# Expert tiles of a routed FFN on one core: gate and up products formed transposed from staged weights, in place of a transpose of their product

## The chip, the cores and the metric

The kernel runs on one NeuronCore of a Trainium2 chip. The metric is device time in microseconds (us), the median of several executions. One further execution was taken with the profiler: it gives the page and the trace that are read here.

## What is computed

The input `x` has 8 sequences of 256 tokens with 128 channels, all float32. A layer norm and an attention with extra keys and values come first, then a layer norm and a feed-forward layer with 8 experts, of which every token uses 2:

```python
def ffn(gw, uw, dw):
    g = jnp.einsum('bsh,ih->bsi', x, gw)
    u = jnp.einsum('bsh,ih->bsi', x, uw)
    return jnp.einsum('bsi,hi->bsh', jax.nn.silu(g) * u, dw)
expert_out = jax.vmap(ffn)(gate_w, up_w, down_w)
output = jnp.einsum('ebsh,bse->bsh', expert_out, combine)
```

Here h is 128 (the channels), i is 512 (the hidden width of an expert), and `combine` holds the two routing weights of a token. The attention is the larger part of the program; the change touches only the loop over the experts' rows.

## The kernel before

The kernel has two stages, each a block with one hand-written program for each engine: `attend` (some 328 us) and `experts`. Engines are tied by semaphores only; what an engine does is done in the order in which its program is written.

`experts` first routes: for every token it finds the two experts, sorts the 4096 picks (2048 tokens, 2 experts each) by expert, and pads each expert's rows to whole tiles of 128 rows. That makes at most 39 tiles, called slots. `table` holds the expert number of each slot; it is computed on the chip, so an engine that needs the weights of slot j loads the number into a register (`value_load` of `table`) and addresses the weights by that register. All gate, up and down weights lie in SBUF from long before (`m.gate`, `m.up`, `down`).

Then the slot loop runs. `slots(step, n)` writes `step(i, r)` for j = 4i + r out in full on each engine, and `exists(i, r, shift)` says whether slot j + shift is one of the 39. A slot goes through these steps before the change:

- GpSimd (POOL) gathers its 128 rows of h from HBM to `x_in` by an indirect DMA (L867), three slots ahead.
- TensorE (PE) transposes them to `t_ps[0]`, called `xT_ps` (L1110); VectorE (DVE) copies that to `xT` (L1015), channels on partitions, rows along the free dimension.
- PE multiplies with `xT` as the stationary operand and the expert's gate weights, 512 columns, as the moving one, to `gate_ps` (L1118), then with the up weights to `up_ps` (L1121). Rows of the tile are on partitions.
- ScalarE (ACT) takes Silu of `gate_ps` to `silu` (L901), DVE multiplies `up_ps` by it to `hidden` (L1023).
- One step later PE transposes the four 128x128 parts of `hidden` to `at_ps` (L1138), and ACT copies them to `hiddenT` (L905): hidden units on partitions.
- Two steps later PE multiplies the four parts of `hiddenT`, stationary, with the expert's down weights, to `t_ps[1]`, called `y_ps` (L1130); DVE copies that to `y_out` (L1031), and POOL scatters the rows to `pick_outs` in HBM (L873).

So in step j PE does, in this order: gate and up of slot j, the transpose of x of slot j + 1, the down product of slot j - 2, the transposes of hidden of slot j - 1. `xT`, `silu`, `hiddenT`, `gate_ps`, `up_ps` and `at_ps` have two buffers, `xT_ps` and `y_ps` one each, `x_in` and `y_out` four.

When the last rows are in HBM, SyncE and ACT read both picks of every token back (L819), and ACT and DVE weigh and add them to x (L912, L1039, L1044). Around the loop PE also runs idle matmuls (L1055), identity by identity, whose results nobody reads.

A float32 matmul stands in the trace as two passes, each with a weight load (LDWEIGHTS, engine PEld) and a MATMUL; a transpose has one pass.

## Time and profile before

| | us |
|---|---|
| median of 3 runs | 521.59 (520.45 to 523.0) |
| the profiled execution | 525.17 |
| its span, first to last instruction | 523.4 |
| slot loop in it, first gate matmul to last store issued | 378.2 to 507.6 |
| PE busy, of the span | 487.7 (93%) |
| DVE / ACT / POOL busy | 350.1 / 295.0 / 166.9 |

Instructions of each engine are listed with their start and length from the profile; a bracket behind one says how long the engine was idle before it and which instruction of which engine released it. Times in the trace are counted from the start of the span. The ends of matmuls are modelled, so the distance between starts of matmuls tells more than their length.

### The profile page before, as it was taken

The numbers are of one execution on the slowest core, as the hardware profiler recorded it, in microseconds if no ns is written. First come the engines' busy times: TensorE is split into PE (matmuls) and PEld (weight loads), VectorE is DVE, ScalarE is ACT, GpSimd is POOL, SyncE is SP. The second block draws the span as 40 slices with busy tenths as digits, with TensorE's granted clock in tenths as the row PEclk, the third lists the DMA queues.
The fourth block names the chain that finished last, engine by engine and source line by source line (L and its number), as shares of the span: only waits on it lengthen the run. The fifth ranks groups of instructions, "written<-read, shape, count | busy, mean of one in ns | idle before, by whom it ended". The sixth has DMA issues, their size and how long they took to land. (4 is left out here: it accounts for less than half of the span.)

```text
span 523.4 us, 10666 instructions
## 1 busy us (share of the span) xinstructions
PE 487.7 (93%) x3748; PEld 311.0 (59%) x3748; DVE 350.1 (67%) x631; ACT 295.0 (56%) x598; POOL 166.9 (32%) x299
## 2 busy tenths in 40 slices
PE   7999999999999999999999997897989999999950
PEld 7755555555555555555555543796856666666640
DVE  7897897888888887987988840758433333333325
ACT  2257787787777877777777876211033333333313
POOL 7242402312312412312310000104336656666520
PEclk9999999999999999999999999868799999999995
DMA  7513134243342343322121100700111111111107
GB/s 195 132 33 98 42 103 115 65 124 92 88 132 65 94 122 88 92 74 65 41 73 46 40 3 0 219 25 0 20 22 47 42 41 45 42 42 41 36 28 238
DMA packets 27590, 38.09 MB, mean 73 GB/s; under 512 B 5572, under 2 KB 14404, under 8 KB 27540
## 3 DMA queue, kind: packets, MB, share of 16 engines
q1 hardware_dynamic: 22068, 29.74, 20.8%
q0 software_dynamic: 2496, 5.12, 3.6%
q10 hardware_dynamic: 2976, 2.56, 1.6%
q8 instruction: 32, 0.52, 0.4%
q14 instruction: 18, 0.15, 0.1%
HBM read 16.52 MB, written 4.65 MB: 40 GB/s over the span
## 5 line engine op out<-in xcount | busy, mean ns | idle before, releaser
L469 DVE TENSOR_REDUCE max_part<-max_ps 128x2 f32<-128x1024 f32 (+1 forms) x192 | 225.9, 1221 | 35.4 <-PE max_ps L567 28.6
L428 ACT ACTIVATE probs<-ring_ps 128x512 f32<-128x512 f32 x384 | 198.6, 603 | 48.2 <-PE ring_ps L590 45.0
L590 PE MATMUL ring_ps<-blocks,keys 64*128 64x512 f32 x384 | 150.0, 467 | 2.1 <-ACT probs L428 1.7
L600 PE MATMUL pv_ps<-probs,value_cols 128*32 128x256 f32 x1536 | 102.6, 385 | 0.0
L590 PEld LDWEIGHTS ring_ps<-blocks,keys 64*128 64x128 f32 x384 | 64.5, 184 | 31.6 <-ACT probs L428 25.3
L567 PE MATMUL max_ps<-keys,blocks 64*128 64x512 f32 x256 | 81.5, 426 | 0.8 <-DVE max_part L469 0.4
L1023 DVE TENSOR_TENSOR hidden<-up_ps,silu 128x512 f32<-128x512 f32 x39 | 27.0, 692 | 76.2 <-PE up_ps L1121 69.9
L600 PEld LDWEIGHTS pv_ps<-probs,value_cols 128*32 128x32 f32 x1536 | 40.2, 109 | 40.0 <-issue 13.7
L905 ACT ACTIVATE hiddenT<-at_ps 128x512 f32<-128x512 f32 x39 | 23.3, 597 | 65.4 <-PE at_ps L1138 65.4
L341 POOL CAST maxes<-rowmax 128x8 fp32r<-128x8 f32 x32 | 6.4, 198 | 166.4 <-DVE rowmax L476 166.4
L873 POOL DMA_INDIRECT pick_outs<-y_out,target x39 | 38.5, 988 | 45.4 <-DVE y_out L1031 45.4
L567 PEld LDWEIGHTS max_ps<-keys,blocks 64*128 64x128 f32 x256 | 40.7, 185 | 18.8 <-issue 8.7
L1130 PEld LDWEIGHTS t_ps<-down,hiddenT 128*128 128x128 f32 x312 | 38.0, 192 | 12.9 <-issue 12.9
L867 POOL DMA_INDIRECT x_in<-h_rows,source x39 | 38.0, 975 | 20.6 <-issue 12.4
L901 ACT ACTIVATE silu<-gate_ps 128x512 f32<-128x512 f32 x39 | 23.3, 597 | 37.3 <-PE gate_ps L1118 34.9
L572 PE MATMUL max_ps<-keys,blocks 64*128 64x256 f32 x256 | 42.8, 293 | 0.4 <-DVE max_part L469 0.4
L1130 PE MATMUL t_ps<-down,hiddenT 128*128 x312 | 41.4, 276 | 1.5 <-ACT hiddenT L905 1.5
L1118 PE MATMUL gate_ps<-gate,xT 128*128 x78 | 40.3, 598 | 2.1 <-DVE xT L1015 1.6
L1121 PE MATMUL up_ps<-up,xT 128*128 x78 | 39.8, 592 | 0.0
L572 PEld LDWEIGHTS max_ps<-keys,blocks 64*128 64x128 f32 x256 | 31.9, 185 | 8.9 <-issue 4.9
L302 POOL COPY value_cols<-ctx_v_sb 128x128 f32<-128x128 f32 x32 | 9.3, 291 | 52.5 <-PE pv_ps L600 48.6
L1121 PEld LDWEIGHTS up_ps<-up,xT 128*128 128x128 f32 x78 | 14.8, 190 | 18.6 <-issue 18.6
(150 smaller groups left out, 519.5 us busy)
## 6 DMA issues: line engine op xcount, KB each, us to landing
keys<-parts SPq DMA_DIRECT2D x96, 96.0 KB
blocks<-masked SPq DMA_DIRECT2D x93, 64.0 KB
ctx_v_sb<-ctx_v_dram SPq DMA_DIRECT2D x8, 256.0 KB, 2.7
gate<-gateT_dram SPq DMA_DIRECT2D x8, 256.0 KB, 2.8
up<-upT_dram SPq DMA_DIRECT2D x8, 256.0 KB, 2.7
raw<-ctx_kT_dram SPq DMA_DIRECT2D x7, 256.0 KB, 2.6
h_rows<-h SPq DMA_DIRECT2D x4, 256.0 KB, 5.2
y_in<-pick_outs SPq DMA_DIRECT2D x4, 256.0 KB, 5.6
```

What stands on the lines that cost most here:

```text
L428: act.activation(probs[par][:, k, PAIR * a:PAIR * (a + 1)], bank("exp", s * XUNITS + u)[:].rearrange("p (g n) -> p g n", n=N), ACT.Exp).th ...
L469: vec.reduce_max(out, bank, axis=AX.X).then_inc(max_done, 1)
L567: mm = pe.matmul(max_ps[w % 2][:, a * BANK:(a + 1) * BANK], blocks[rows, t, g, i * P:(i + 1) * P], keys[rows, t, 0:NC_], start=True, stop= ...
L572: mm = pe.matmul(max_ps[w % 2][:, first:first + N], blocks[rows, t, w - G, i * P:(i + 1) * P], keys[rows, t, NC_:KEYS], start=True, stop=True)
L590: pe.matmul(ps[:], keys[rows, t, k * P:(k + 1) * P], blocks[rows, t], start=True, stop=True)\
L600: mm = pe.matmul(pv_ps[ROWS * g:ROWS * (g + 1), 0:N], value_cols[:, t, k, g, :], probs[q % 2][:, k, g, :], start=(k == 0), stop=(k == KT - 1))
L867: pool.indirect_dma_start(x_in[:, j % 4, :], None, h_dram, bass.IndirectOffsetOnAxis(ap=source[:, j:j + 1], axis=0))\
L873: pool.indirect_dma_start(outs_dram, bass.IndirectOffsetOnAxis(ap=target[:, j:j + 1], axis=0), y_out[:, j % 4, :], None).then_inc(y_stored ...
L1023: vec.tensor_tensor(hidden[:, r % 2, :], up_ps[r % 2][:], silu[:, r % 2, :], ALU.mult)\
L1118: pe.matmul(gate_ps[r % 2][:], xT[:, r % 2, :], m.gate[:, bass.ds(e, 1), :].rearrange("p a i -> p (a i)"), start=True, stop=True).then_inc ...
L1121: pe.matmul(up_ps[r % 2][:], xT[:, r % 2, :], m.up[:, bass.ds(e, 1), :].rearrange("p a i -> p (a i)"), start=True, stop=True).then_inc(up_ ...
L1130: mm = pe.matmul(y_ps[:, 0:C], hiddenT[:, r % 2, c, :], down[:, bass.ds(e, 1), c, :].rearrange("p a h -> p (a h)"), start=(c == 0), stop=( ...
```

## The change

The gate and up products are formed the other way round. The weights become the stationary operand, in four parts of 128 hidden units each, and `xT`, 128 columns, the moving one. The result then has hidden units on partitions, rows along the free dimension, which is what the down product wants as its stationary operand. So the four transposes of `hidden`, the two `at_ps` buffers and ACT's copy to `hiddenT` go away, and DVE's multiplication writes `hiddenT` itself.

The weights as stationary operand are not addressed by a register: ACT copies the gate and the up weights of the next slot's expert (128x512 each) from `m.gate` and `m.up` to `staged`, which has two buffers, and PE reads them there. For this ACT loads the expert number in every slot (`value_load`), which PE did for its gate and up products.

The down product moves from step j + 2 to step j + 1, DVE's copy of y with it, and on DVE the copy of `xT` of the next slot now stands ahead of the multiplication.

```diff
+            def stage(j, r):
+                e = act.value_load(table[0:1, bass.ds(j, 1)], min_val=0, max_val=E - 1)
+                wait_for(act, up_filled, j - 1)
+                act.activation(staged[:, r % 2, 0], m.gate[:, bass.ds(e, 1), :].rearrange("p a i -> p (a i)"), ACT.Copy)\
+                   .then_inc(gate_staged, 1)
+                act.activation(staged[:, r % 2, 1], m.up[:, bass.ds(e, 1), :].rearrange("p a i -> p (a i)"), ACT.Copy)\
+                   .then_inc(up_staged, 1)
+
             def step(i, r):
                 j = 4 * i + r
+                if exists(i, r, 1):
+                    stage(j + 1, r + 1)
                 if exists(i, r, 0):
                     act.wait_ge(gate_filled, j + 1)
                     wait_for(act, act_done, j - 1)
                     act.activation(silu[:, r % 2, :], gate_ps[r % 2][:], ACT.Silu).then_inc(silu_done, 1)
-                if exists(i, r, -1):
-                    act.wait_ge(actT_filled, j)
-                    wait_for(act, y_filled, j - 2)
-                    act.activation(hiddenT[:, (r - 1) % 2], at_ps[(r - 1) % 2][:].rearrange("p (c n) -> p c n", n=P),
-                                   ACT.Copy).then_inc(actT_copied, 1)
-
-            slots(step, SLOTS + 1)
+
+            act.wait_ge(table_ready, 1)
+            act.wait_ge(m.gate_up_in, 32 * E)
+            stage(0, 0)
+            slots(step, SLOTS)
...
             def step(i, r):
                 j = 4 * i + r
+                if exists(i, r, 1):
+                    copy_xT(j + 1, r + 1)
                 if exists(i, r, 0):
                     vec.wait_ge(silu_done, j + 1)
                     vec.wait_ge(up_filled, j + 1)
-                    wait_for(vec, actT_filled, j - 1)
-                    vec.tensor_tensor(hidden[:, r % 2, :], up_ps[r % 2][:], silu[:, r % 2, :], ALU.mult)\
+                    wait_for(vec, y_filled, j - 1)
+                    vec.tensor_tensor(hiddenT[:, r % 2].rearrange("p c n -> p (c n)"), up_ps[r % 2][:], silu[:, r % 2, :], ALU.mult)\
                        .then_inc(act_done, 1)
-                if exists(i, r, 1):
-                    copy_xT(j + 1, r + 1)
-                if exists(i, r, -2):
-                    vec.wait_ge(y_filled, j - 1)
...
+                if exists(i, r, -1):
+                    vec.wait_ge(y_filled, j)
...
+            def hidden_rows(ps, weights, x):
+                for c in range(IC):
+                    mm = pe.matmul(ps[:, c * P:(c + 1) * P], weights[:, c * P:(c + 1) * P], x, start=True, stop=True)
+                return mm
+
             def step(i, r):
                 j = 4 * i + r
                 if exists(i, r, 0):
-                    e = expert(j)
                     pe.wait_ge(xT_copied, j + 1)
+                    pe.wait_ge(gate_staged, j + 1)
                     wait_for(pe, silu_done, j - 1)
-                    pe.matmul(gate_ps[r % 2][:], xT[:, r % 2, :], m.gate[:, bass.ds(e, 1), :].rearrange("p a i -> p (a i)"),
-                              start=True, stop=True).then_inc(gate_filled, 1)
+                    hidden_rows(gate_ps[r % 2], staged[:, r % 2, 0], xT[:, r % 2, :]).then_inc(gate_filled, 1)
+                    pe.wait_ge(up_staged, j + 1)
                     wait_for(pe, act_done, j - 1)
-                    pe.matmul(up_ps[r % 2][:], xT[:, r % 2, :], m.up[:, bass.ds(e, 1), :].rearrange("p a i -> p (a i)"),
-                              start=True, stop=True).then_inc(up_filled, 1)
+                    hidden_rows(up_ps[r % 2], staged[:, r % 2, 1], xT[:, r % 2, :]).then_inc(up_filled, 1)
                 if exists(i, r, 1):
                     transpose_x(i, r, 1)
-                if exists(i, r, -2):
-                    e = expert(j - 2)
-                    pe.wait_ge(actT_copied, j - 1)
-                    wait_for(pe, y_copied, j - 2)
+                if exists(i, r, -1):
+                    e = expert(j - 1)
+                    pe.wait_ge(act_done, j)
+                    wait_for(pe, y_copied, j - 1)
...
-                if exists(i, r, -1):
-                    pe.wait_ge(act_done, j)
-                    wait_for(pe, actT_copied, j - 2)
-                    for c in range(IC):
-                        mm = pe.transpose(at_ps[(r - 1) % 2][:, c * P:(c + 1) * P],
-                                          hidden[:, (r - 1) % 2, c * P:(c + 1) * P], m.ident[:])
-                    mm.then_inc(actT_filled, 1)
```

On PE, in the middle of the slot loop, this stands in a row before (a TENSOR_LOAD with the two ISA behind it is a `value_load`, other ISA rows compute an address from the register; a MATMUL row stands for both passes with their weight loads):

```order
L1138 MATMUL at_ps<-ident,hidden 128x128 [waits actT_copied,act_done]
L1138 MATMUL at_ps<-ident,hidden 128x128 x3
L1104 TENSOR_LOAD table
L1104 ISA x2
L1118 ISA [waits silu_done,xT_copied]
L1118 MATMUL gate_ps<-gate,xT 128x512
L1121 REGISTER_ALU [waits act_done]
L1121 MATMUL up_ps<-up,xT 128x512
L1110 MATMUL t_ps<-ident,x_in 128x128 [waits xT_copied,x_loaded2]
L1104 TENSOR_LOAD table
L1104 ISA x2
L1130 ISA [waits y_copied,actT_copied]
```

And this is the same place on PE with the change (L1122 is `hidden_rows`, L1142 the down product):

```order
L1122 MATMUL gate_ps<-xT,staged 128x128 [waits silu_done,gate_staged,xT_copied]
L1122 MATMUL gate_ps<-xT,staged 128x128 x3
L1122 MATMUL up_ps<-xT,staged 128x128 [waits act_done,up_staged]
L1122 MATMUL up_ps<-xT,staged 128x128 x3
L1118 MATMUL t_ps<-ident,x_in 128x128 [waits xT_copied,x_loaded0]
L1112 TENSOR_LOAD table
L1112 ISA x2
L1142 ISA [waits y_copied,act_done]
L1142 MATMUL t_ps<-down,hiddenT 128x128
```

Two matmuls of 512 columns became eight of 128, four transposes and one `value_load` are gone, and the down product waits for DVE (`act_done`) instead of ACT (`actT_copied`).

On ACT, from the last routing operation into the slot loop, before:

```order
L894 ACTIVATE weight<-gap 128x32 [waits gap_ready]
L901 ACT_TABLE_LOAD
L901 ACTIVATE silu<-gate_ps 128x512 [waits gate_filled] x2
L905 ACTIVATE hiddenT<-at_ps 128x512 [waits actT_filled]
L901 ACTIVATE silu<-gate_ps 128x512 [waits act_done,gate_filled]
L905 ACTIVATE hiddenT<-at_ps 128x512 [waits actT_filled]
```

And with the change, from the second slot's copies on (L897 is the `value_load`, L899 and L901 the copies, L911 Silu; the first slot's copies stand just ahead in the same form):

```order
L899 ACTIVATE staged<-gate 128x512
L901 REGISTER_ALU
L901 ACTIVATE staged<-up 128x512
L911 ACT_TABLE_LOAD
L911 ACTIVATE silu<-gate_ps 128x512 [waits gate_filled]
L897 TENSOR_LOAD table
L897 ISA x2
L899 ISA [waits up_filled]
L899 ACTIVATE staged<-gate 128x512
L901 REGISTER_ALU
L901 ACTIVATE staged<-up 128x512
L911 ACTIVATE silu<-gate_ps 128x512 [waits gate_filled]
```

One copy of 128x512 a slot went away and two came, with a `value_load` ahead of them; the one load of the table for Silu stands behind the copies of the first two slots.

## Rows read from the trace of the kernel before

**Rows 1.** The chain of waits over one slot: start, length, engine, output, line.
```profile
428.89 0.86 PE gate_ps L1118 x2
429.75 0.86 PE up_ps L1121 x2
430.61 0.11 PE t_ps L1110
430.72 0.89 PE t_ps L1130 x8
431.62 0.44 PE at_ps L1138 x4
```

**Rows 2.** Stages: length, PE, PEld, DVE, ACT, POOL busy, clock granted (1.00 is full), DMA.
```profile
328.00:332.00 4.00, 3.79 (x34) 3.83 (x35) 3.79 (x27) 1.28 (x1) 2.58 (x13) 1.00 0.26 74
380.00:500.00 120.00, 118.34 (x627) 79.67 (x626) 44.18 (x112) 44.63 (x75) 68.63 (x70) 1.00 0.14 39
```

**Rows 3.** Timeline, weight loads with 128 matmul columns: idle matmuls, then one down product.
```profile
328.18 4.54 PEld L1055 LDWEIGHTS at_ps<-ident 128*128 128x128 f32 x40 [0.95 <-issue]
...
433.61 0.97 PEld L1130 LDWEIGHTS t_ps<-down,hiddenT 128*128 128x128 f32 x8 [0.29 <-issue]
```

**Rows 4.** One line's instructions (down product): length in ns, minimum, median, maximum.
```profile
L1130 PEld LDWEIGHTS t_ps<-down,hiddenT x312: 186/192/192, 386.2 to 505.6; 128*128 128x128 f32 x156
```

**Rows 5.** PE's sequencer, one slot: a `value_load`, then the down product's address computations.
```profile
L1104 PEldq TENSOR_LOAD <-table x1: 297/297/297, 432.0 to 432.0; - x1
L1104 PEldq FUSED_REGOPS  x1: 151/151/151, 432.4 to 432.4; - x1
...
L1130 PEldq FUSED_REGOPS  x4: 46/46/46, 432.8 to 433.2; - x4
```

**Rows 6.** Groups of ACT: count, busy us, mean ns, idle before and its releaser.
```profile
L901 ACT ACTIVATE silu<-gate_ps 128x512 f32<-128x512 f32 x39 | 23.3, 597 | 37.3 <-PE gate_ps L1118 34.9 <-issue 2.4
L905 ACT ACTIVATE hiddenT<-at_ps 128x512 f32<-128x512 f32 x39 | 23.3, 597 | 65.4 <-PE at_ps L1138 65.4
L912 ACT ACTIVATE y_in<-y_in,weight 128x128 f32<-128x128 f32 x16 | 5.0, 389 | 9.5 <-DMA y_in<-pick_outs 9.5
```

**Rows 7.** Timeline of the first slot, with the table of experts and its first gate product.
```profile
371.17 0.17 DVE L1002 CAST table<-slot_e 1x40 int32<-1x40 f32 x1
...
377.44 0.27 PE L1110 MATMUL t_ps<-ident,x_in 128*128 128x128 f32 x1
377.75 0.29 DVE L1015 COPY xT<-t_ps 128x128 f32<-128x128 f32 x1 [5.41 <-issue]
378.18 0.30 PEld L1118 LDWEIGHTS gate_ps<-gate,xT 128*128 128x128 f32 x2 [0.70 <-issue]
...
381.30 1.12 PE L1118 MATMUL gate_ps<-gate,xT 128*128 x2 [1.03 <-DVE xT L1015]
```

**Rows 8.** Timeline of POOL in the middle of the loop, one slot's scatter and a gather.
```profile
429.07 0.99 POOL L873 DMA_INDIRECT pick_outs<-y_out,target  x1 [0.90 <-DVE y_out L1031]
430.36 0.97 POOL L867 DMA_INDIRECT x_in<-h_rows,source  x1 [0.30 <-issue]
```

**Rows 9.** Timeline of the end of the loop, from the last gate product to the last scatter.
```profile
498.51 1.02 PE L1118 MATMUL gate_ps<-gate,xT 128*128 x2
...
499.37 1.02 PE L1121 MATMUL up_ps<-up,xT 128*128 x2
...
500.49 0.69 DVE L1023 TENSOR_TENSOR hidden<-up_ps,silu 128x512 f32<-128x512 f32 x1 [1.92 <-PE up_ps L1121]
...
504.12 0.60 ACT L905 ACTIVATE hiddenT<-at_ps 128x512 f32<-128x512 f32 x1 [1.77 <-PE at_ps L1138]
...
504.86 1.15 PE L1130 MATMUL t_ps<-down,hiddenT 128*128 x8 [0.77 <-ACT hiddenT L905]
506.05 0.29 DVE L1031 COPY y_out<-t_ps 128x128 f32<-128x128 f32 x1 [2.07 <-PE t_ps L1130]
506.62 0.97 POOL L873 DMA_INDIRECT pick_outs<-y_out,target  x1 [1.39 <-DVE y_out L1031]
```

More of the change, by code:

```diff
@@ L787, in experts @@
         xT = sb("xT", [P, 2, P])
-        silu, hidden = sb("silu", [P, 2, I]), sb("hidden", [P, 2, I])
+        silu, staged = sb("silu", [P, 2, I]), sb("staged", [P, 2, 2, I])
         hiddenT = sb("hiddenT", [P, 2, IC, P])
@@ L793, in experts @@
         gate_ps, up_ps = [psum(f"gate_ps{i}") for i in range(2)], [psum(f"up_ps{i}") for i in range(2)]
-        at_ps = [psum(f"at_ps{i}") for i in range(2)]
+        spare_ps = psum("spare_ps")
         xT_ps, y_ps = t_ps
@@ L1054, in idle @@
                 for _ in range(turns):
-                    pe.matmul(at_ps[0][:, 0:P], m.ident[:], m.ident[:], start=True, stop=True)
+                    pe.matmul(spare_ps[:, 0:P], m.ident[:], m.ident[:], start=True, stop=True)
             idle(20)
@@ L1133, in step @@
                     mm.then_inc(y_filled, 1)
[L1134 to L1140 removed]
             transpose_x(0, 0, 0)
[L1143 removed]
+            slots(step, SLOTS + 1)
 def kernel(x, ctx_2048, L0_xattn_w_qkv, L0_xattn_w_proj, L0_xattn_b_proj, L0_ffn_conf_w, L0_ffn_conf_b,
```

13 lines of the change are left out of this document (6 added, 7 removed).

## The prediction

> **What bounds the kernel now.** The change touches only the slot loop, so I first asked the chain of waits what sets the time there. From 378 us to the last slot it holds nothing but PE: one slot is gate 0.86, up 0.86, transpose of x 0.11, down 0.89, transposes of hidden 0.44, in all 3.16 us [rows 1], without a gap. The stage table agrees: PE is busy 118.3 of 120 us at a granted clock of 1.00, while ACT has 44.6, DVE 44.2 and POOL 68.6 us [rows 2]. So what PE is relieved of counts in full until another engine's loop, or the chain from one slot to the next, gets longer than PE's. From the first gate product at 378.18 to the last at 498.51 [rows 7, 9] lie 38 slots at 3.17 us. Then comes a tail that is no longer PE alone: 8.11 us from the last gate product to the issue of the last scatter at 506.62 [rows 9].
>
> **PE's work in a slot.** The four transposes go: minus 0.44 us [rows 1]. Gate and up lose 2 x 0.86 = 1.72 us and become eight matmuls of 128 columns, each of two passes. What does such a pass cost, with a weight load of its own? The down product has this form: 8 passes in 0.89 us, 0.111 each [rows 1]. But its instructions might only have piled up in the queue behind the long gate and up matmuls. The idle matmuls have nothing long ahead of them: 40 weight loads in 4.54 us, so 39 steps and one load of 0.19, are 0.1115 each [rows 3, 4], at a clock of 1.00 [rows 2]. I take 0.1115: 16 x 0.1115 = 1.784, plus 0.06 against before. The streamed columns are the same in number, only the fixed part of a pass comes four times as often. The new slot is 1.784 + 0.11 + 0.89 = 2.785 us, 0.38 less than before.
>
> The stationary operand is 128x128 float32 in both forms, so a pass could at best do without its fixed part: 1.72 instead of 1.784, or 37 x 0.064 = 2.4 us over the loop; that is how far the time could lie below.
>
> Can the sequencer feed that? A slot has 25 passes, 50 instructions. In the down product four groups of an address computation (46 ns) and four instructions start at 432.8 to 433.2 [rows 5], so an instruction takes at most some 30 ns: 50 x 0.03 = 1.5 us. One `value_load` is left; from its start to the first address computation behind it are 0.8 us [rows 5]. With 0.18 for the addresses that makes 2.5 of 2.785 us. It fits, and the `value_load` that is gone pays for it.
>
> **The chain between slots on PE and DVE.** The gate product of slot j+1 waits for `xT`. Before, 1.33 us (down and transposes) lay between the transpose of x and that product, now 0.89. From the transpose's start to DVE's copy are 0.31 us, the copy takes 0.29, and PE's next weight load comes 0.14 later [rows 7]: 0.74 us, against 0.11 + 0.89 - 0.11 = 0.89 when that load is due. This rests on the new order on DVE, with the copy ahead of the multiplication (0.69 us [rows 9]); behind it, it would be 0.5 late. The margin is 0.15 us and the whole edit costs nothing if it holds. The down product of slot j now comes in step j+1, a whole slot behind its multiplication; that has some 1.5 us to spare. DVE has 0.29 + 0.69 + 0.29 = 1.27 us of work.
>
> **ACT.** The copy to `hiddenT` (0.60 us) goes, two copies of 128x512 from SBUF to SBUF come. The trace has none of that size: from PSUM it is 0.60, and 128x128 within SBUF takes 0.39 [rows 6]. The lower bound is 0.60; with the 0.1 by which the small SBUF row exceeds what I estimate for 128 columns from PSUM, 0.70. I take 0.65 each. ACT then works 0.60 + 1.30 = 1.90 us. If the `value_load` runs ahead on the sequencer, as PE's does, it is hidden behind Silu and the wait for `up_filled`. If ACT first has to finish, 0.8 us come on top: 2.7 us with my value, 2.8 with 0.70, and a wake-up on top of it 2.85. So between nothing and 0.07 us a slot; I take nothing. Staging is one slot ahead: it starts when the up product of the slot before has left the buffer and is done some 2 us before PE wants it. Silu is queued behind the two copies, and only the multiplication, with 0.7 us to spare, waits for it. The first slots' copies start at 371.34 with `table` [rows 7] and the table load for Silu (1.3 us) follows; all is over at about 376.5, before the first gate product is there. This start costs nothing.
>
> **POOL** needs 0.99 + 0.30 + 0.97 + 0.30 = 2.56 us for a scatter and a gather [rows 8]. Before, it waited 0.90 us in every slot [rows 8], now 0.2. It stays hidden, but is the next engine in line.
>
> **Start and tail.** Slot 0 has no down product to cover `xT`: the first distance is 1.784 + 0.74 + 0.11 = 2.63 us. Then 37 x 2.785 = 103.0. The first gate product, whose start stands 0.1 early as its load starts with it, thus gives the last one at 378.28 + 105.7 = 483.9 instead of 498.5: 14.6 us. Tail, from the last gate product: before, up, transposes of two slots, two ACT copies and two down products, 8.11 us. Now both products have ended at 1.95, DVE multiplies from 2.05 to 2.74, PE starts the last down product 0.14 later (as after ACT's copy, 504.72 to 504.86), 1.15 us, y is copied to 4.35, and POOL would issue at 4.63. But the scatter of the slot before starts at about 3.45 and holds POOL for 1.27 us: 4.72 [rows 8, 9]. That saves 3.4 us. What follows (landing, reading back, adding) is untouched.
>
> **Sum.** 14.6 + 3.4 = 18.0 us. Against the profiled execution of 525.17 us that is 507.2; against the median of 521.59, 3.6 us lower for reasons outside a PE-bound loop at full clock, it is 503.6 us.
>
> **The rivals.**
>
> Slower: *the weight loads are not hidden*. Sixteen instead of four loads a slot come in gate and up. If each held the array for its 0.192 us [rows 4] in place of running beside the matmul ahead, a slot would cost 16 x 0.19 = 3.1 us more, about 120 us in all: 624 us. It decides from a pass of 0.14 us on, since 18.0 us over 39 x 16 passes are 0.029 each above 0.1115. Against it stand two sequences of the same shape at 0.111 [rows 3]. For it: the moving operand of gate and up now sits in the same `xT` for 16 passes and the weights come from tiles that ACT is writing beside them, which no row shows. Chance 0.03.
>
> The two loads in rows 3 follow each other at 0.11 us with all 128 rows of the array in use. The Trainium skill, "TensorE: Matmul & The Clock Gate", section "Measured speedup vs the span model" with the list "What overlaps and what doesn't" ahead of it, states that a weight load runs beside a matmul only when the row group differs; by that rule this rival would come true. The trace disagrees, so the rule does not raise its chance.
>
> *ACT is the bound.* With copies of 0.70 and a `value_load` that waits, 2.85 to 3.0 us a slot: 37 x 0.07 to 0.22 gives 2.5 to 8 us back, 506 to 512. The 37.3 and 65.4 us of idle before its two operations [rows 6] speak against. Chance 0.11.
>
> *`xT` comes late.* If the copy, its semaphore and PE's sequencer need 0.1 to 0.2 us more than in the first slot, PE stands still for that in every slot: 504 to 508 with the margin deducted, up to 510. Chance 0.08.
>
> *POOL is the bound.* With one wake-up of 0.3 not hidden, 2.85 us: 506. Chance 0.05.
>
> *No change.* PE's busy time could fall and the loop still keep 3.16 us, if DMA landings set its pace; but gathers run three slots ahead and the scatter waits for y, not y for it. 520 to 523. Chance 0.03.
>
> **How the numbers follow.** The forecast, PE at 2.785 us a slot, has 0.70: 503.6 us. Its own range, with 1.5 us of scatter between executions and part of the 2.4 us of the fixed part downwards, is 501 to 506. To hold eight in ten I go up into the three rivals that lose a part: 500.5 to 510. A measurement of this kernel tells about 0.5% from no change. Faster by over 0.5%: 0.70 + 0.11 + 0.08 + 0.05 = 0.94; within 0.5%: 0.03; slower: 0.03.
>
> **What would show it.** In the profile after: the chain in the middle of the loop is PE alone, with 2.78 us from gate to gate; the weight loads of gate and up 0.111 us apart; ACT waits for `up_ps` ahead of the gate copy; copies of 0.6 to 0.7 us; the last gate product at 484 and the last scatter at 488.6 us. The forecast falls if PE shows idle time ahead of its gate product released by DVE (`xT`) or ACT (`staged`), if the passes stand further apart, or if POOL's waits for y vanish.

## The result: slower, where faster was forecast

| | us |
|---|---|
| before, median of 10 runs beside the changed kernel | 522.98 (520.45 to 525.32) |
| changed kernel, median of 10 runs | 532.77 (530.1 to 535.36) |
| ratio, 95% interval | 1.0184 (1.015 to 1.0217) |
| its profiled execution / its span | 532.11 / 530.4 |
| forecast, range | 503.6, 500.5 to 510 |

The changed kernel is 1.8% slower than the kernel before; its interval does not reach 1.

The chain of waits of the changed kernel, over one and a half turns of its loop (start, length, what):

```profile
409.97 0.67 PE gate_ps L1122 x6
410.64 0.89 PE up_ps L1122 x8
411.54 0.11 PE t_ps L1118
411.65 0.96 PE t_ps L1142 x8
...
412.66 3.68 another core or an unknown queue
...
416.37 0.30 DVE xT L1023
416.67 0.04 issue
416.71 1.16 PE gate_ps L1122 x8
```

The pieces of PE are those of the forecast: up 0.89, transpose 0.11, down about 0.9. What is new is 3.68 us in which the chain finds no releaser, and then a copy of `xT`. In [rows 1] no such piece stood.

The same stage as the second in [rows 2] (length, PE, PEld, DVE, ACT, POOL busy, granted clock, DMA):

```profile
380.00:500.00 120.00, 98.49 (x835) 95.64 (x834) 38.42 (x102) 58.58 (x101) 64.68 (x66) 0.99 0.12 37
```

PE is busy for 98.5 us of 120 instead of 118.3, at nearly the same granted clock (0.99; one stretch of 3.4 us stood at half). It is no longer the bound. ACT, which got the new copies, has 58.6 us. Nobody is busy all the time: something is waited for.

The timeline shows for what. First an ordinary slot, then the next (start, length, engine, line, what; in brackets the idle time before and its releaser):

```profile
425.86 0.27 PE L1118 MATMUL t_ps<-ident,x_in 128*128 128x128 f32 x1
...
426.17 0.29 DVE L1023 COPY xT<-t_ps 128x128 f32<-128x128 f32 x1 [1.46 <-PE t_ps L1118]
...
426.86 1.06 PE L1122 MATMUL gate_ps<-xT,staged 128*128 128x128 f32 x8
...
427.75 1.06 PE L1122 MATMUL up_ps<-xT,staged 128*128 128x128 f32 x8
...
428.64 0.27 PE L1118 MATMUL t_ps<-ident,x_in 128*128 128x128 f32 x1
...
429.35 0.60 ACT L911 ACTIVATE silu<-gate_ps 128x512 f32<-128x512 f32 x1 [2.05 <-PE gate_ps L1122]
430.85 0.29 DVE L1023 COPY xT<-t_ps 128x128 f32<-128x128 f32 x1 [3.42 <-remote]
430.91 0.63 ACT L899 ACTIVATE staged<-gate 128x512 f32 x1 [0.96 <-remote]
...
431.20 1.16 PE L1122 MATMUL gate_ps<-xT,staged 128*128 128x128 f32 x8 [1.39 <-DVE xT L1023]
```

In the first slot DVE's copy starts 0.31 us after the transpose, as in [rows 7]. In the second it starts 2.21 us after it, although DVE is idle; ACT, which waits for `up_filled`, is let go 0.06 us later. Silu starts 1.71 us after the start of the last gate matmul (427.64), in an ordinary slot 0.31. Semaphores that PE had raised at different moments are seen nearly together, up to 1.9 us later than usual. The trace's events of the semaphores, which no row prints, say the same: from the start of the matmul that raises it to the update are 0.29 us, but in every second slot mostly 1.4 to 2.3 us (2.7 at most), for gate, up, x and y alike; every recorded update from DVE and ACT comes 0.01 us after its instruction's end. I call such a stretch a **hold**. The slots take 2.9 and 4.35 us by turns: from the first gate product (374.98) to the last (508.29) 38 distances of 3.51 us, where 2.785 was forecast.

What is different on POOL, beside [rows 8]:

```profile
403.26 0.99 POOL L873 DMA_INDIRECT pick_outs<-y_out,target  x1 [2.38 <-DVE y_out L1039]
404.55 0.97 POOL L867 DMA_INDIRECT x_in<-h_rows,source  x1 [0.30 <-PE t_ps L1118]
405.94 0.99 POOL L873 DMA_INDIRECT pick_outs<-y_out,target  x1 [0.42 <-issue]
407.23 0.97 POOL L867 DMA_INDIRECT x_in<-h_rows,source  x1 [0.30 <-issue]
410.51 0.99 POOL L873 DMA_INDIRECT pick_outs<-y_out,target  x1 [2.30 <-DVE y_out L1039]
```

Before, POOL issued two indirect DMAs and then waited 0.9 us, so that the third of any three started 3.16 us after the first. Now four stand in a row, the third 2.68 us after the first (403.26 to 405.94), and the pause of 2.3 us comes after them.

The distance alone can't be all of it, as the start of the loop shows. There POOL issues gathers only, and in the kernel before five of them stand in a row:

```profile
373.23 1.22 POOL L867 DMA_INDIRECT x_in<-h_rows,source  x1 [8.20 <-DVE source L1010]
...
378.50 0.95 POOL L867 DMA_INDIRECT x_in<-h_rows,source  x1 [0.30 <-issue]
```

The first distance is 1.52 us, the other three are 1.25, closer than any in the loop. Yet the first copy of `xT` starts 0.31 us after its transpose (377.44 and 377.75 in [rows 7]), and the first Silu no later than in other slots. In the changed kernel the same five gathers made the first Silu 0.98 us late. What a row of requests needs besides being close is not shown by any run here; what follows is about gathers and scatters by turns.

### The profile page after: what moved, and what is told of

Its sections match the earlier page's. It is cut to its first block and busy times, and to the rows that moved or that the text cites. A ratio compares the mean times of both kernels' runs of the same rounds, so it can differ in the third digit from the quotient of the medians.

```text
span 530.4 us, 11295 instructions
## 1 busy us (share of the span) xinstructions
PE 477.9 (90%) x4060; PEld 338.0 (64%) x4060; DVE 348.2 (66%) x631; ACT 316.4 (60%) x637; POOL 167.2 (32%) x299
## 3 DMA queue, kind: packets, MB, share of 16 engines
q10 hardware_dynamic: 2976, 2.56, 1.5%
## 5 line engine op out<-in xcount | busy, mean ns | idle before, releaser
L1023 DVE COPY xT<-t_ps 128x128 f32<-128x128 f32 x39 | 11.4, 292 | 93.9 <-remote 52.6
L1122 PE MATMUL gate_ps<-xT,staged 128*128 128x128 f32 x312 | 43.9, 285 | 22.4 <-DVE xT L1023 22.4
L1122 PEld LDWEIGHTS gate_ps<-xT,staged 128*128 128x128 f32 x312 | 38.6, 195 | 25.9 <-DVE xT L1023 25.9
L911 ACT ACTIVATE silu<-gate_ps 128x512 f32<-128x512 f32 x39 | 23.2, 596 | 49.1 <-PE gate_ps L1122 46.4
L899 ACT ACTIVATE staged<-gate 128x512 f32 x39 | 24.6, 631 | 40.2 <-DVE table L1010 17.4
L1122 PE MATMUL up_ps<-xT,staged 128*128 128x128 f32 x312 | 42.0, 279 | 0.0
L1142 PE MATMUL t_ps<-down,hiddenT 128*128 x312 | 41.3, 275 | 0.6 <-DVE y_out L1039 0.6
L1122 PEld LDWEIGHTS up_ps<-xT,staged 128*128 128x128 f32 x312 | 38.8, 196 | 0.0
L1142 PEld LDWEIGHTS t_ps<-down,hiddenT 128*128 128x128 f32 x312 | 37.9, 192 | 0.8 <-issue 0.8
```

What stands on the lines that cost most here:

```text
L899: act.activation(staged[:, r % 2, 0], m.gate[:, bass.ds(e, 1), :].rearrange("p a i -> p (a i)"), ACT.Copy)\
L911: act.activation(silu[:, r % 2, :], gate_ps[r % 2][:], ACT.Silu).then_inc(silu_done, 1)
L1122: mm = pe.matmul(ps[:, c * P:(c + 1) * P], weights[:, c * P:(c + 1) * P], x, start=True, stop=True)
L1142: mm = pe.matmul(y_ps[:, 0:C], hiddenT[:, (r - 1) % 2, c, :], down[:, bass.ds(e, 1), c, :].rearrange("p a h -> p (a h)"), start=(c == 0), ...
```

## The experiments

Every time is of one execution, with the kernel before at 520.1 to 525.3 beside it; where an interval is given, it is the median of six. "Per slot" is the distance from the first to the last gate product over 38.

### Is it PE's new order, ACT's copies or the data?

*wide_staged*: gate and up as one 512-column matmul each, from the staged weights. The output isn't the reference's, since the product comes out untransposed and down takes it as it is (so too in the two wide_direct kernels).

```diff
-                    hidden_rows(gate_ps[r % 2], staged[:, r % 2, 0], xT[:, r % 2, :]).then_inc(gate_filled, 1)
+                    pe.matmul(gate_ps[r % 2][:], xT[:, r % 2, :], staged[:, r % 2, 0], start=True, stop=True).then_inc(gate_filled, 1)
```

> The changed kernel with its staging copies on ACT, but the staged weights are the moving operand in two matmuls of 512 columns. Leaves out the transposition of the hidden values as well, so y is not the reference's. Theory A (dense 128-column passes): 2.72 us a slot, no late semaphore, 17 to 21 us under before. Theory B (ACT's copies, their traffic in SBUF or their value_load): 3.4 to 3.6 us a slot as in the changed kernel. Theory C: 3.1 to 3.6 us.

518.48 us, 3.07 per slot. Holds are there, in fewer slots: the dense 128-column passes are not needed for them.

*wide_direct*: the same, but from `m.gate` and `m.up` by a register, with no copies on ACT.

```diff
-                if exists(i, r, 1):
-                    stage(j + 1, r + 1)
...
-                    hidden_rows(gate_ps[r % 2], staged[:, r % 2, 0], xT[:, r % 2, :]).then_inc(gate_filled, 1)
+                    e = expert(j)
+                    pe.matmul(gate_ps[r % 2][:], xT[:, r % 2, :], m.gate[:, bass.ds(e, 1), :].rearrange("p a i -> p (a i)"), start=True, stop=True).then_inc(gate_filled, 1)
```

> The changed kernel's schedule (no transposes of hidden, down product one slot behind, copy of xT first on DVE), but gate and up as before: xT stationary, 512 columns of m.gate and m.up moving, addressed by a register on PE; no staging on ACT. Leaves out the transposes, so the hidden values stand untransposed in hiddenT and y is not the reference's. In the changed kernel every second slot's semaphores of PE come 1.4 to 2 us late. Theory A (a dense row of 128-column passes is what PE cannot sustain): none late here, a slot at 1.72 + 0.11 + 0.89 = 2.72 us, total 17 to 21 us under the kernel before. Theory B (ACT's copies into staged disturb PE): the same. Theory C (something outside PE, gathers and scatters or the new order, does not allow a slot under 3.2 us): a slot stays at 3.1 to 3.6 us and the late semaphores are there too.

520.35 us, 3.21 per slot, no hold: none of the three theories has both. This misled at first. My edit had put the `value_load` behind the wait for `xT_copied`, which cost PE 0.48 us in every slot (2.72 + 0.48 = 3.20). POOL had its pause again, the third request 3.20 us after the first:

```profile
403.43 0.99 POOL L873 DMA_INDIRECT pick_outs<-y_out,target  x1 [0.94 <-DVE y_out L1036]
404.73 0.97 POOL L867 DMA_INDIRECT x_in<-h_rows,source  x1 [0.31 <-issue]
406.63 0.99 POOL L873 DMA_INDIRECT pick_outs<-y_out,target  x1 [0.93 <-DVE y_out L1036]
```

*wide_direct2* reads the expert's number ahead of that wait.

> As wide_direct (gate and up as one 512-column matmul each, straight from the weights of the expert, no staged copies by ScalarE, down and the rest as in the changed kernel), but the expert's number is read ahead of the wait for xT_copied, so that the 0.48 us of sequencer work a slot that stood behind that wait is hidden. TensorE has 2.72 us of work a slot and two indirect DMAs a slot come from GpSimd. Theory D: it runs as wide_staged did, late updates in some slots, 3.0 to 3.3 us a slot, 515 to 523 us, no better than wide_direct (3.21, 520.4), because the pause that GpSimd had there is gone. Rival (the many short matmuls or the staged copies are needed for a hold): no late update, 2.75 to 2.85 us a slot, 502 to 507 us.

513.08 us, 3.04 per slot, and the holds are back, with up to six requests in a row 1.28 us apart. So the short matmuls and the copies are not needed; the range given was missed by 2 us on the fast side, since slots without a hold are at 2.72 to 2.82.

*no_copies* (ACT stages slots 0 and 1 only, later slots use those weights) and *zero_weights* (`scale=0.0` in the staging copies); neither computes the reference:

```diff
-                if exists(i, r, 1):
-                    stage(j + 1, r + 1)
...
-                    pe.wait_ge(gate_staged, j + 1)
+                    pe.wait_ge(gate_staged, min(j + 1, 2))
```

> The changed kernel, but ACT stages only the weights of the first two slots, and all later slots use these again: 128-column passes in full number, without ACT's copies and value_load in the loop; the experts of later slots are wrong. Theory A (dense 128-column passes): still 3.4 to 3.6 us a slot, every second slot late. Theory B (ACT's copies): 2.8 us a slot, total 15 to 18 us under before. Theory C: 3.1 to 3.6 us.

> The changed kernel with all instructions, but ACT's copies have scale 0, so that the staged weights are zeros and y is zero. If the delay depends on the data that toggle in the array (a limit on power), a slot falls to 2.8 us and the total to 15 to 18 us under before. If it depends on instructions and their timing alone (theories A and B), nothing changes against the changed kernel: 3.5 us a slot, some 532 us.

533.93 and 531.49 us, 3.49 and 3.51 per slot: as the changed kernel. So neither ACT's copies nor the values that PE multiplies make the loss.

### Is it POOL's indirect DMAs?

*no_gathers*: the first four slots' x is gathered and used again by all. *gathers_on_sp*: x comes as plain copies of fixed blocks on SP's queue, POOL only scatters. Both take rows other than those routed.

```diff
+            for j in range(SLOTS):
+                if j >= 4:
+                    sp.wait_ge(xT_filled, j - 3)
+                sp.dma_start(x_in[:, j % 4, :], h_dram[(j % TILES) * P:(j % TILES + 1) * P, :]).then_inc(x_loaded[j % 4], 16)
...
-                if j + 3 < SLOTS:
-                    load(j + 3)
-                if j >= 2:
-                    store(j - 2)
+                store(j)
```

> The changed kernel, but GpSimd gathers only the rows of the first four slots and the loop uses them again; the scatters stay. So GpSimd has one indirect DMA a slot instead of two; the rows of later slots are wrong. Theory D (GpSimd's indirect DMAs: as soon as they follow each other without a pause, as four in a row do in every second slot of the changed kernel, PE's semaphore updates are held back until some 1.9 us after the last of them is issued): no late semaphore, 2.78 us a slot, total 15 to 19 us under the kernel before. Theory E (PE's own row of instructions is too dense, whatever GpSimd does): 3.4 to 3.6 us a slot as in the changed kernel, with every second slot late.

> The changed kernel, but the rows of a slot come by a plain DMA of 64 KB issued by SyncE (a fixed block of h in place of the routed rows, so the output is not the reference's); GpSimd keeps the scatters. The traffic is the same in bytes, what is gone is GpSimd's share in the gather. Theory D: 2.78 us a slot, no late semaphore. If it is the traffic of the gathers in SBUF or HBM that holds PE: 3.1 to 3.6 us a slot as in the changed kernel. Theory E: also 3.4 to 3.6.

502.63 and 505.56 us, both 2.785 per slot to the third digit, no hold. The stage table of gathers_on_sp (columns as above):

```profile
380.00:480.00 100.00, 100.00 (x899) 100.00 (x898) 42.45 (x108) 62.68 (x108) 34.00 (x36) 1.00 0.15 46
```

PE has no idle time at all, with the same bytes moved. This is the loop of the forecast; only POOL's gathers keep the changed kernel from it.

*pool_compute2*: as gathers_on_sp, and in place of each gather POOL does a `tensor_copy` of 128x512 values behind the same wait for `xT_filled`; the scatters stay where they are in POOL's program.

```diff
-                if j + 3 < SLOTS:
-                    load(j + 3)
+                if j + 3 < SLOTS:
+                    work(j + 3)
```

> The changed kernel with x brought by plain copies of fixed blocks on SP's queue, and in the place of each gather on GpSimd a tensor_copy of 128 x 512 values from SBUF to SBUF, behind the same wait for xT_filled; the rows taken are not the ones routed, all else is computed. GpSimd is as busy as in the changed kernel (about 1 us of work in place of each gather), its waits are the same, but one indirect DMA a slot is left instead of two. Theory D (the indirect DMAs hold the updates): no late update, 2.79 us a slot, 503 to 508 us. Rival F (a GpSimd that is busy, or that stands at a semaphore of TensorE's while another is due, holds the updates, whatever it executes): late updates as in the changed kernel, 3.3 to 3.5 us a slot, 525 to 535 us.

507.19 us, 2.785 per slot, no hold, with POOL busy for 54 of 95 us:

```profile
385.00:480.00 95.00, 95.00 (x854) 95.00 (x853) 40.21 (x103) 59.62 (x103) 53.95 (x68) 1.00 0.16 47
```

It is not that POOL is busy or stands at PE's semaphores. It is the indirect gathers beside the scatters.

*before_three*: the kernel **before**, with one more indirect gather in each slot, to a tile nobody reads.

```diff
+                pool.indirect_dma_start(x_more[:, j % 4, :], None, h_dram,
+                                        bass.IndirectOffsetOnAxis(ap=source[:, j:j + 1], axis=0))\
+                    .then_inc(x_again[j % 4], 16)
```

> The kernel before with one gather more a slot, into a tile that nobody reads: three indirect DMAs a slot on GpSimd, PE's work as it was. Theory D: GpSimd needs 3 x 1.28 = 3.8 us a slot and is never idle, PE's semaphore updates come late here as well, although PE runs the old sequence with 512-column matmuls, and a slot takes 3.9 to 5.5 us. Theory E: no late semaphore; a slot takes 3.8 to 3.9 us by GpSimd's work alone.

571.3 us, 4.41 per slot, where POOL alone would need 3 x 1.27 = 3.81. The old order of PE is held too, without anything of the change. Two rows, of DVE and of ACT, released by nothing that the trace can name:

```profile
409.42 0.69 DVE L1030 TENSOR_TENSOR hidden<-up_ps,silu 128x512 f32<-128x512 f32 x1 [4.78 <-remote]
...
412.32 0.60 ACT L912 ACTIVATE hiddenT<-at_ps 128x512 f32<-128x512 f32 x1 [3.79 <-remote]
```

### Does a pause on PE, or more room between the pieces, cure it?

*padded*: four idle transposes in each slot of PE in the changed kernel, so that it needs 3.22 us.

```diff
+                    for c in range(IC):
+                        pe.transpose(spare_ps[:, c * P:(c + 1) * P], m.ident[:], m.ident[:])
```

> The changed kernel with four more transposes of the identity behind each down product, results unread: PE has 0.44 us more a slot, 3.22 us in all, which leaves GpSimd its pause of about 0.7 us. Theory D: no late semaphore, 3.22 us a slot, so the padded kernel is 8 to 12 us faster than the changed one and about level with the kernel before. Theory E (PE too dense): still late, 3.5 to 4.0 us a slot.

531.33 us, 3.51 per slot: a miss. After a first distance of 2.69 us four ran at 3.23 to 3.33 without a hold. Then once the y of two slots came close together, POOL issued three requests within 2.91 us (388.47, 390.07, 391.38), a hold followed, y came bunched, and POOL had four in a row for good. An average pause is not enough: it looks as if one hold bunches the requests that make the next.

*deep*: x transposed two slots ahead, down two slots behind, a third buffer for `xT`, `staged` and `hiddenT`, so that a late semaphore should be harmless.

```diff
-                if exists(i, r, 1):
-                    transpose_x(i, r, 1)
-                if exists(i, r, -1):
-                    e = expert(j - 1)
+                if exists(i, r, 2):
+                    transpose_x(i, r, 2)
+                if exists(i, r, -2):
+                    e = expert(j - 2)
```

> The changed kernel with each slot's pieces spread over more slots: x is transposed two slots ahead instead of one (three xT buffers, two PSUM banks for the transposes), down runs two slots behind instead of one (three hiddenT buffers, two banks for y), and staged has three buffers. No instruction is added on any engine. What is sought is whether a late semaphore of TensorE still costs time once nothing needs it within 2.2 us. Theory D (software indirect DMAs that follow one another on GpSimd hold back TensorE's semaphore updates by 1.4 to 2.2 us, and the loss arises because the chains of the slot have a margin of 0.15 us): the late updates stay in the trace, but TensorE no longer waits for them; 2.79 us a slot (the period without late updates) to 2.9, and 38 slots x (3.51 - 2.79) = 27 us less than the changed kernel: 503 to 509 us, faster than both kernels. Rival 'GpSimd is the bound': each slot needs two indirect DMAs, and if held updates also hold up GpSimd's own waits for xT_filled and y_copied, it can't keep to 2.58 us a slot: 3.1 to 3.5 us a slot, 517 to 533 us. Rival 'something in TensorE's own order': 3.5 us a slot as in the changed kernel.

532.94 us, ratio to before 1.02 (1.0143 to 1.0256), 3.49 per slot: a miss. Holds stayed (up is seen 2.1 to 2.7 us after its last matmul's start, ordinarily 0.29), and my edit had used up another reserve. The table of PE's waits (engine, output, line, releaser: us in total, times, longest):

```profile
PE t_ps L1147 <- issue: 6.3, 11, 0.7
PE spare_ps L1147 <- issue: 3.5, 7, 0.6
PE t_ps L1121 <- DMA x_in<-h_rows,source: 2.7, 5, 0.8
PE more_ps L1121 <- DMA x_in<-h_rows,source: 2.0, 3, 1.0
```

x is wanted a slot earlier but gathered no earlier, so PE waits for landings. The idle time ahead of the down product (t_ps and spare_ps L1147) I read as its `value_load`, queued behind that wait and no longer hidden. Whether room alone would do, with gathers further ahead, stays open.

### How far apart must the indirect DMAs stand?

Reading the starts of POOL's requests in the loop, from its first scatter on: where the third of three started 3.04 us or more after the first in every place (before, wide_direct), no update of PE was late; in the changed kernel it started within 2.8 us in 31 places, and one was late at each of them. Of the seven kernels that follow, three have 1.5 requests a slot and four have two. half_gathers came first, to see whether fewer requests were enough; the other six were to test the distance.

*half_gathers*, *half_paced*, *half_long*: every second x by a plain copy on SP (those rows are not the ones routed); the last two with a pause on POOL behind each request, a `tensor_copy` of 128 and of 384 columns.

```diff
-            for j in range(SLOTS + 2):
-                if j + 3 < SLOTS:
+            for j in range(SLOTS):
+                if j % 2 == 1 and j + 3 < SLOTS:
                     load(j + 3)
-                if j >= 2:
-                    store(j - 2)
+                store(j)
```

> The changed kernel with every second gather (the odd slots') taken from GpSimd and made a plain copy of a fixed block of 128 rows on SP's queue; the rows of the odd slots are therefore not the ones routed there, all else is computed. GpSimd has 1.5 indirect DMAs a slot instead of 2, that is one in 1.86 us at TensorE's 2.79 us a slot, where one alone takes 1.25 to 1.29. Theory D as it stood (three or four indirect DMAs in a row make a hold): rows of three with pauses between, few or no late updates, 2.79 to 2.95 us a slot, 505 to 511 us. If a hold needs only two indirect DMAs in a row, as some of the releases of the changed kernel could be read: 3.1 us a slot or more, 517 us or more. If only the number of rows moved by indirect DMA counts: half-way between the kernels with no and with all gathers on GpSimd, 3.15 us a slot, 519 us.

> As half_gathers (the odd slots' x comes by a plain copy of a fixed block on SP's queue, so those rows are not the ones routed), with the small tensor_copy of paced behind each indirect DMA of GpSimd. In half_gathers three indirect DMAs came within 2.79 us in every second slot (427.70, 428.97, 430.49) and the slots took 3.83 and 2.79 us by turns. Here three take at least 3.14 us, and GpSimd has 1.5 x 1.57 = 2.36 us of work a slot, under TensorE's 2.79. Theory D2: no late update, 2.79 us a slot, 503 to 508 us. Rival 'the number counts': 3.3 to 3.4 us a slot as in half_gathers, 524 to 528 us.

> As half_paced, with the copy at 128 x 384 values (about 0.51 us), so that requests stand 1.67 us apart, the third at least 3.34 us after the first, and GpSimd has 1.5 x 1.67 = 2.5 us of work a slot, under TensorE's 2.79. The rows of the odd slots are not the ones routed. Theory D2: no late update, 2.79 us a slot, 503 to 508 us, so that the period of the changed TensorE order is reached with GpSimd still issuing gathers and scatters. Rival 'any gather of GpSimd beside this order of TensorE costs it': 3.4 us a slot as in half_gathers and half_paced, 525 to 530 us.

526.3, 529.05 and 536.9 us; 3.41, 3.47 and 3.61 per slot. All three missed on the slow side. On the time they decide nothing, for a reason that the chain of half_long shows:

```profile
411.04 0.98 POOL pick_outs L890
412.01 0.00 issue
412.01 0.51 POOL pad L877
412.53 0.16 issue
412.69 2.38 DMA x_in<-h_rows,source
415.07 0.33 issue
415.40 0.33 PE t_ps L1135
```

I had moved the scatter two steps forward. The gather then stands behind a scatter that waits for a y of nearly the same slot, and is itself wanted 1.3 slots later: the landing of x is on the path, and every pause on POOL lengthens it. On the holds they do speak: where the third request came 2.79 and 2.98 us after the first (half_gathers, half_paced) every second Silu started 0.5 us late, and where it came 3.3 us after (half_long) none did by more than 0.15. Updates came 0.5 us late where only three requests stood in a row (half_gathers, half_paced), up to 2.4 us in the changed kernel with four, up to 4.5 us in before_three with nine. So the number in a row may count for how late they come; no run changes it alone (wide_direct2, with six, has up to 1.8).

*paced*, *paced_once*, *deep_paced*: the changed kernel (and deep) with a pause of one `tensor_copy`, 128 x 128 values, behind each indirect DMA (in paced_once behind the gathers alone).

```diff
+            def pause():
+                if pauses[0]:
+                    pool.wait_ge(paused, pauses[0])
+                pool.tensor_copy(pad[:], lane_index[:]).then_inc(paused, 1)
+                pauses[0] += 1
```

> The changed kernel with one small tensor_copy on GpSimd (128 x 128 values, 0.29 us by the profile of before) behind each indirect DMA, nothing else; everything is computed. It adds 0.58 us of GpSimd work to each slot, so that two indirect DMAs take at least 2 x (0.98 + 0.29 + 0.30) = 3.14 us from the first's start to that of the third. Theory D2, read from all traces so far: TensorE's updates are held when the third of three indirect DMAs of GpSimd starts less than about 3 us after the first (in before and in wide_direct, where it starts 3.14 to 3.3 us after, no update was late; in the changed kernel, where it starts 2.6 to 2.9 us after, all 32 such places have a late one). By it no update is late, GpSimd is the bound, 3.14 to 3.25 us a slot: 39 slots x 0.3 us less than the changed kernel, 517 to 522 us, although only work was added. Rival 'GpSimd's time adds to the path' (its work is what the slot waits for): 3.5 + 0.58 = 4.1 us in every second slot or more, 540 us or above. Rival 'what holds is the number of indirect DMAs a slot, not their distance': as the changed kernel, 3.5 us a slot, 530 to 535 us.

> As paced, but with the small tensor_copy behind the gather alone: from the first to the third of three indirect DMAs at least 2.56 + 0.29 = 2.85 us. Theory D2 (bound of about 3 us for three): still too close, late updates in many slots, 3.3 to 3.5 us a slot, 524 to 533 us. If the bound lies at 2.8 us or below: no late update and 2.85 to 2.9 us a slot, 505 to 510 us, faster than both kernels.

> The kernel deep (x transposed two slots ahead, down two slots behind, a third buffer for xT, hiddenT and staged, two banks for x and for y) with the small tensor_copy of paced behind each indirect DMA; everything is computed. Theory D2: no late update, and since nothing on TensorE waits for the slot before, GpSimd alone sets 3.14 us a slot; with the loop's start as in before this is 39 x (3.16 - 3.14) and some 2 us at the ends less than before: 516 to 521 us, same as or up to 1.3% faster than before. If one early hold starts a lasting pattern of bunched requests, as in padded: 3.4 us a slot, 528 us or more.

paced: 527.93 us, ratio to before 1.0109 (1.0062 to 1.0157), 3.38 per slot. paced_once: 530.38, 3.51. deep_paced: 535.37, 1.023 (1.0182 to 1.0277), 3.49. paced and deep_paced missed what the distance was to give, on the slow side; the time of paced_once fell into the range for requests that are still too close (524 to 533), and that of deep_paced to its rival, a pattern that an early hold starts (528 or more). The pause came out shorter than meant, as it took the place of a part of the 0.30 us between two requests. POOL in paced:

```profile
420.51 1.00 POOL L877 DMA_INDIRECT x_in<-h_rows,source  x1 [0.16 <-issue]
421.52 0.29 POOL L871 COPY pad<-lane_index 128x128 f32<-128x128 f32 x1
421.99 1.00 POOL L884 DMA_INDIRECT pick_outs<-y_out,target  x1 [0.17 <-issue]
...
423.45 1.00 POOL L877 DMA_INDIRECT x_in<-h_rows,source  x1 [0.16 <-issue]
```

1.47 us apart, the third 2.94 after the first; the loop has 32 such places, and each had a late update. In paced_once the third came 2.75 to 2.9 us after the first, and the slots alternated like those of the changed kernel. Deep_paced stayed in deep's troubles.

*paced_long*: paced with 128 x 288 values.

```diff
-                pool.tensor_copy(pad[:], lane_index[:]).then_inc(paused, 1)
+                pool.tensor_copy(pad[:], h[:, 0:3, 0:96]).then_inc(paused, 1)
```

> As paced, with a longer tensor_copy on GpSimd behind each indirect DMA (128 x 288 values, about 0.43 us between the 0.29 of 128 columns and the 0.62 of 512); everything is computed. In paced the copy took the place of a part of the 0.30 us between two requests, so that they stood only 1.46 us apart and the third started 2.92 us after the first, not 3.14: 32 of 34 such places still had a late update. Here they stand 1.0 + 0.43 + 0.16 = 1.59 us apart, the third 3.18 us after the first, as in before (3.14) and wide_direct (3.2), where none was late. Theory D2 (bound between 2.92 and 3.14 us for three): no late update, GpSimd is the bound, 3.18 to 3.25 us a slot, 518 to 523 us: less than paced (527.9) although GpSimd has more work, and as fast as before, no faster. Rival 'the distance is not it': late updates stay and slots of 4.4 us stay in alternation, 527 to 540 us.

515.82 us, ratio to before **0.9872 (0.983 to 0.9915)**: 1.3% faster than the kernel before, and 3.1% than the changed kernel, each set against its own before (0.9872 / 1.0184 = 0.969). Expected were 518 to 523 us; it came out faster. The chain in the middle of the loop, then two stages:

```profile
441.65 1.00 POOL x_in L877
442.66 0.00 issue
442.66 0.44 POOL pad L871
443.10 0.17 issue
443.27 1.00 POOL pick_outs L884
```

```profile
385.00:415.00 30.00, 30.00 (x271) 30.00 (x271) 12.54 (x32) 18.83 (x33) 26.72 (x38) 1.00 0.15 44
420.00:490.00 70.00, 65.18 (x548) 61.61 (x546) 25.79 (x66) 38.24 (x66) 62.41 (x89) 1.00 0.16 43
```

Requests stand 1.59 to 1.62 us apart, 1.60 in the mean, for over 100 us, one behind the other, and no update of PE is late: each of the 39 copies of `xT` starts 0.31 to 0.37 us after its transpose, each Silu 0.31 after the last gate matmul's start. So a row of any length is harmless when it is wide enough: with 1.47 us between requests the holds are there, with 1.60 they are gone, on otherwise the same program, and 0.14 us more work per request makes it 12 us faster. For some 14 slots PE runs at 2.79 us a slot without idle time (first stage), living on x that is there and leaving y in its buffers. When these are used up POOL is the bound, 2 x 1.60 = 3.20 us a slot (second stage and the chain), 3.06 in the mean over the loop. My 3.18 to 3.25 per slot had left out that start.

## Why the prediction was wrong, point by point

- **PE's work in a slot: right.** 2.785 us in every kernel without holds (no_gathers, gathers_on_sp, pool_compute2), passes 0.111 apart (426.86 to 427.75 are eight). The rival of weight loads that are not hidden is out. The Trainium skill ("TensorE: Matmul & The Clock Gate", section "The mechanism", list "What overlaps and what doesn't") states that a weight load overlaps with matmuls in flight only when the row group differs. This trace disagrees for this form of matmul: all 25 loads of 128 rows a slot, 0.19 us each [rows 4], fit beside the passes here.
- **The chain over `xT`: right.** Its margin of 0.15 us held in those kernels, where PE is busy for all of the stage. It was also what made the loss: a semaphore 2 us late goes past a margin of 0.15 us almost in full, 4.35 instead of 2.79 us. The rival "`xT` comes late" had weighed 0.1 to 0.2 us, not 2.
- **ACT: right.** The copies take 0.63 and 0.61 us (0.65 taken), and no_copies gains nothing. The groups of the changed kernel:

```profile
L899 ACT ACTIVATE staged<-gate 128x512 f32 x39 | 24.6, 631 | 40.2 <-DVE table L1010 17.4
L911 ACT ACTIVATE silu<-gate_ps 128x512 f32<-128x512 f32 x39 | 23.2, 596 | 49.1 <-PE gate_ps L1122 46.4
```

- **POOL: this is the step that failed.** "Before, it waited 0.90 us in every slot [rows 8], now 0.2. It stays hidden, but is the next engine in line." As a sum of work that was true, 2.56 of 2.785. (The two waits are counted differently: the 0.90 hold the 0.30 that stand ahead of every request and that the 2.56 count as work. The slack fell from 3.16 - 2.56 = 0.60 to 0.22 us.) But the pause was more than slack. It kept the third request 3.16 us after the first; without it the third comes 2.6 to 2.8 us after, and PE's semaphores are held. The rival "POOL is the bound" named the engine at 506 us; it priced it by its work (0.07 us a slot) and had no term for what its DMAs do to another engine (0.72 us a slot). Nor did any rival hold it: the only one slower than before was given 0.03, for the weight loads. Two of the signs I had named came true in every second slot: POOL's waits for y vanish, and PE stands idle ahead of its gate product, released by DVE's `xT` (431.20 above).
- **Start: right within 0.1.** First distance 2.54 us in gathers_on_sp and pool_compute2, 2.63 forecast.
- **Tail: 0.5 us short.** From the last gate product to the last scatter 5.18 us, not 4.72:

```profile
510.34 0.69 DVE L1033 TENSOR_TENSOR hiddenT<-up_ps,silu 128x512 f32<-128x512 f32 x1 [1.55 <-PE up_ps L1122]
...
511.18 0.29 DVE L1039 COPY y_out<-t_ps 128x128 f32<-128x128 f32 x1
...
511.71 1.15 PE L1142 MATMUL t_ps<-down,hiddenT 128*128 x8 [0.58 <-DVE y_out L1039]
...
513.47 0.97 POOL L873 DMA_INDIRECT pick_outs<-y_out,target  x1 [0.76 <-DVE y_out L1039]
```

  The multiplication started on time; but the last down product waits for the only `y_ps`, whose copy stands behind that multiplication on DVE.

The sum closes: 507.2 (the forecast on the profiled execution) + 38 x 0.723 = 27.5 + 0.5 for the tail - 3.3, since this execution's loop began at 374.98 and not at 378.28, is 531.9, measured 532.11. The start of the loop moves by up to 6 us between the traces of all these kernels (372.8 to 378.9), with nothing changed ahead of it; the predicted range had 1.5 us for that.

**Shown**: there are no holds without POOL's gathers in the loop (three kernels), they come on the old PE order too, and they go when gathers and scatters by turns stand 1.60 us apart. **Open**: by what path they reach PE's semaphores and no others', where the bound lies between 1.47 and 1.60 us of even spacing (pairs 1.29 apart with a pause behind them are harmless, as in [rows 8]), why gathers alone at 1.25 us, ahead of the loop, made no update late in the kernel before, and why wide matmuls saw fewer holds.

## What to carry to other kernels

Before you shorten a loop, look at what the idle time of every engine in it does, not only how much it is: on an engine that issues indirect DMAs the pause may be what keeps the others undisturbed. If a chain shows a piece without a releaser and several engines wake together after it, compare the spacing of GpSimd's requests in a good and in a bad slot, and try a small pause between them; here the cure was to add work (paced_long). When an experiment moves one instruction, look at what else now stands behind a wait: wide_direct, deep and the three half kernels measured that beside what they were made for.

## What was not expected of the hardware

- Indirect gathers and scatters of GpSimd by turns, 1.27 to 1.48 us from start to start, in the changed kernel four in a row: PE's semaphore updates reach the other engines mostly 1.4 to 2.3 us after the matmul's start instead of 0.29, and then together, while the matmuls themselves go on at 0.111 us a pass. At 1.60 us none is late. DVE's and ACT's updates are not touched. Gathers alone at 1.25 us did this in some kernels and not in others.
- A small operation behind an indirect DMA on GpSimd costs less than its length: a copy of 0.29 us lengthened the distance by 0.17 (1.30 to 1.47), one of 0.44 by 0.30.
- From the start of an indirect DMA on GpSimd to its first packet are 1.56 us for a scatter and 1.68 for a gather in the changed kernel, within 0.2 us in a hold too. The Trainium skill ("DMA: Bandwidth & Descriptors", section "Latency and other measured facts") gives about 1 us to the first byte for this path; the trace has more.
